# The router's exponentials as a power of e on GpSimd, in a four-stage layer kernel

### What is the reference?

```python
# stage 1: gated grouped convolution with an inner layer norm and a small MLP
x = _layernorm(x + _L0_attn_ref(x, ...), axis=-1)
# stage 2: mixture of experts, 8 experts, top 2
def _route(x2d, gate_w, num_experts, top_k):
    scores = jax.nn.softmax((x2d @ gate_w.T).astype(jnp.float32), axis=1)
    top_scores, sel = jax.lax.top_k(scores, top_k)
    ...
# per expert: h = silu(xe @ w1[e]) * (xe @ w3[e]);  out = out + h @ w2[e]
x = _layernorm(x + _L0_ffn_ref(x, ...), axis=-1)
# stage 3: attention with exponential features;  stage 4: a gated MLP of four matmuls
x = _layernorm(x + _L1_attn_ref(x, ...), axis=-1)
x = _layernorm(x + _L1_ffn_ref(x, ...), axis=-1)
return x
```

### What was edited?

The tile `natural` is filled once with e (a sixth memset, which the wait counts). The exponentials leave ScalarE's program, and with them the one-element SiLU behind each. On GpSimd they become `natural ** below`, a tensor_tensor with the operation pow on 128x16 elements: in route step i between the roots of batch i-1 and the later half of the scatters of batch i-4. For batches 5 to 7 they stand between halves of the remaining scatters.

```diff
-MEMSETS = 5
+MEMSETS = 6
...
+        natural = sb("natural", [P, TILES, EXPERTS])
...
+            pool.memset(natural[:, :, :], math.e).then_inc(wt["memset"], 1)
...
+            def exps_of(b):
+                if live(b, BATCHES):
+                    pool.wait_ge(g0["below"], b + 1)
+                    wait(pool, g0["score"], b)
+                    nc.gpsimd.tensor_tensor(exps[:, :, :], natural[:, :, :], below[:, :, :], ALU.pow).then_inc(g0["exps"], 1)
+
             def route_step(i):
                 norm_root(i - 1)
+                exps_of(i - 3)
                 scatter_some(i - 4, range(2, 4))
                 first_root(i - 2)
                 scatter_some(i - 3, range(0, 2))
...
             norm_root(7)
+            exps_of(5)
             scatter_some(4, range(2, 4))
             first_root(6)
             first_root(7)
-            scatter_some(5, range(0, 4))
-            for b in (6, 7):
-                scatter_some(b, range(0, 4))
+            scatter_some(5, range(0, 2))
+            exps_of(6)
+            scatter_some(5, range(2, 4))
+            scatter_some(6, range(0, 2))
+            exps_of(7)
+            scatter_some(6, range(2, 4))
+            scatter_some(7, range(0, 4))
...
-            def exps_of(b):
-                if live(b, BATCHES):
-                    act.wait_ge(g0["below"], b + 1)
-                    wait(act, g0["score"], b)
-                    nc.scalar.activation(exps[:, :, :], below[:, :, :], ACT.Exp).then_inc(g0["exps"], 1)
...
-                if live(i - 3, BATCHES):
-                    exps_of(i - 3)
-                    nc.scalar.activation(touched[:, :], ones[:, 0:1], ACT.Silu)
...
-            exps_of(5)
             high_row(2)
             x1_of(6)
-            exps_of(6)
...
             high_row(5)
-            exps_of(7)
             gate_row(4)
```

More of the change, by code:

```diff
@@ L1 @@
+import math
 import numpy as np
```

### Where does the old version spend its time?

The page is one execution under the profiler, slowest core; times in us unless marked ns, Lnnn a source line. Parts: engine busy times, 40 slices in busy tenths (PEclk is TensorE's granted clock), DMA queues, the critical chain, the costliest instruction groups (busy, mean ns, idle before and its releaser), DMA issues.

```text
span 362.4 us, 8518 instructions
## 1 busy us (share of the span) xinstructions
PE 323.3 (89%) x2540; PEld 295.4 (82%) x2540; DVE 262.1 (72%) x857; ACT 209.8 (58%) x430; POOL 174.0 (48%) x234
## 2 busy tenths in 40 slices
PE   3699999976889999999967999999998999999990
PEld 1588989865869998998866788888787999999990
DVE  2558988876875588587863889977895777666831
ACT  2345777646534554554456887787566767767330
POOL 1013577864467448964787765654011433234200
PEclk9899999999899999999998999999999999999997
DMA  8990001121145525223304000000000000000001
GB/s 259 427 396 10 17 30 33 37 62 37 53 95 148 172 58 177 60 58 93 102 23 132 0 2 2 1 3 0 3 2 1 2 16 15 14 14 1 14 16 33
DMA packets 17034, 23.71 MB, mean 65 GB/s; under 512 B 3425, under 2 KB 14177, under 8 KB 16209
## 3 DMA queue, kind: packets, MB, share of 16 engines
q1 hardware_dynamic: 13712, 17.97, 15.4%
q0 software_dynamic: 2272, 4.69, 3.9%
q10 hardware_dynamic: 1008, 0.53, 0.5%
HBM read 17.45 MB, written 6.73 MB: 67 GB/s over the span
## 4 chain that ended last, share of the span: by engine, by line
PE 53%; DVE 12%; issue 5%; POOL 4%; ACT 2%; POOLq 0%; DVEq 0%
PE ps L1964 9%; PE ps L1965 8%; PE ps L1601 6%; PE ps L1603 5%; PE ps L1602 5%; PE ps L1801 4%; PE ps L1909 3%; PE ps L2027 3%; PE ps L1924 2%; PE ps L1790 2%; DVE sb_stage L1312 2%; ACT sb_stage L737 2%; POOL sb_w_lo L581 1%; PE ps L1936 1%; DVE sb_x_in L1491 1%
## 5 line engine op out<-in xcount | busy, mean ns | idle before, releaser
L1964 PE MATMUL ps<-sb_w_hi,sb_fh_hi 128*128 128x256 f32 x256 | 61.2, 283 | 1.2 <-DVE sb_w_lo L916 0.6
L1965 PE MATMUL ps<-sb_w_lo,sb_fh_hi 128*128 128x256 f32 x256 | 59.8, 278 | 0.0
L1964 PEld LDWEIGHTS ps<-sb_w_hi,sb_fh_hi 128*128 128x128 f32 x256 | 48.2, 188 | 2.4 <-issue 1.1
L1965 PEld LDWEIGHTS ps<-sb_w_lo,sb_fh_hi 128*128 128x128 f32 x256 | 48.2, 188 | 0.0
L461 POOL DMA_INDIRECT routed<-sb_rows_of,sb_row x32 | 32.3, 1011 | 15.8 <-issue 10.2
L609 POOL TENSOR_TENSOR sb_w_lo<-sb_x_in,sb_w_hi 128x256 fp32r<-128x256 f32 x24 | 17.5, 755 | 35.0 <-DVE sb_w_hi L1537 35.0
L1601 PE MATMUL ps<-sb_w_hi,sb_rT_hi 128*128 x78 | 29.3, 376 | 5.4 <-ACT sb_stage L737 2.6
L1801 PE MATMUL ps<-sb_w,sb_stage 128*128 x234 | 32.9, 277 | 0.8 <-ACT sb_stage L743 0.8
L560 POOL DMA_INDIRECT answers<-sb_stage x24 | 25.1, 1048 | 12.2 <-issue 9.1
L581 POOL TENSOR_TENSOR sb_w_lo<-sb_x_in,sb_w_hi 128x512 fp32r<-128x512 f32 x16 | 20.7, 1293 | 19.7 <-DVE sb_w_hi L1398 19.6
L1801 PEld LDWEIGHTS ps<-sb_w,sb_stage 128*128 128x128 f32 x234 | 29.1, 191 | 1.1 <-issue 1.0
(11 more groups left out here) (304 smaller groups left out, 1040.5 us busy)
## 6 DMA issues: line engine op xcount, KB each, us to landing
sb_stage<-in_w SPq DMA_DIRECT2D x2, 1408.0 KB, 13.9
sb_stage<-routed SPq DMA_DIRECT2D x24, 65.0 KB, 2.5
sb_w<-in_w SPq DMA_DIRECT2D x1, 1536.0 KB, 18.5
sb_x_in<-in_x_tok SPq DMA_DIRECT2D x1, 1024.0 KB, 9.6
sb_x_in<-in_ff_h SPq DMA_DIRECT2D x1, 1024.0 KB, 5.5
sb_xT_in<-in_ff_h SPq DMA_DIRECT2D x1, 1024.0 KB, 4.9
sb_got_first<-answers SPq DMA_DIRECT2D x4, 256.0 KB, 3.7
sb_w<-answers SPq DMA_DIRECT2D x4, 256.0 KB, 3.5
```

Source lines behind the costliest of these rows:

```text
L1964: mm(dst, w_hi, x_hi, start=start, stop=False)
L1965: last = mm(dst, w_hi, x_lo, start=False, stop=stop and exact)
```

### What were the times without the change?

| | before |
|---|---|
| median of 3 runs | 363.54 us (360.82 to 367.46) |
| the profiled execution | 364.16 us, span 362.4 us |
| mean granted TensorE clock | 0.979 |
| PE busy | 323.3 us (89%) |
| VectorE (DVE) busy | 262.1 us (72%) |
| ScalarE (ACT) busy | 209.8 us (58%) |
| GpSimd (POOL) busy | 174.0 us (48%) |

### Faster or slower?

Run time went up by 4.1%.

The changed kernel takes 377.97 us (median of 10 runs, 375.46 to 379.8) against 363.53 us before. The ratio is 1.0409, with a 95% interval of 1.0372 to 1.0445: 14.4 us slower. The forecast was 365 us in a range of 359 to 377.

What follows compares the result with a forecast made beforehand. The prediction took TensorE to set the pace of the steps for batches 0 to 4, with GpSimd overrunning it once the pow is added. From 363.53 us, 4.5 us lost and 3 won gave 365 us, range 359 to 377.

Steps and rivals of the forecast that it cites:

- The bound of the steps: While batches 0 to 4 are routed, TensorE is busy 8.37 and 8.67 of 8.70 us per step, so ScalarE's loads shorten nothing.
- The cost of the pow: GpSimd's pow at 128x16: about 1 us if mostly start-up, 4.3 us if by columns; middle cost of 2.5 us likeliest.
- The loss per step: Routing batches 0 to 4: with a 2.5 us pow GpSimd overruns by 0.9 us a step, about 4.5 us over five.
- the roots in the queue: In GpSimd's order the norms' roots queue behind the exponentials, for which VectorE also waits; no size given.
- the 1.6 us to spare: GpSimd has some 7.1 us of work per 8.7 us step; a 1 us pow fits, ending the kernel 2 to 4 us earlier.
- The gain behind the steps: Where routing meets the first expert tiles, 82 to 91 us, dropping table loads of batches 5 to 7 wins 2 to 4 us.
- its price per load: Table loads on ScalarE: 1.28 us each, two per exponential.
- The way to the other side: Pow by columns: GpSimd needs 11.4 us per step, five steps lose 13.5 us, about 2 won later: 375 us.

### Why was the prediction wrong?

The main cause of the 14.4 us: one pow on 128x16 elements takes 2.90 us, and GpSimd, which runs its program in order, has no room for it in the five steps of the convolution in which the exponentials of batches 0 to 4 are taken. The same kernel with an addition of 0.22 us in the place of the pow took 365.6 us instead of 378.0 (ratio to the kernel before 1.002, 0.9978 to 1.0062). The kernel before, with such a pow added on GpSimd whose result nobody reads, took 379.9 us. With the pow for the first five batches alone it took 378.7 us. So the cost is GpSimd's time, not who takes the exponential, and it falls where stage 1 still runs.

**The bound of the steps: right.** The prediction said that TensorE sets the pace before, with ScalarE's table loads hidden. TensorE was busy 40.12 of the five steps' 41.18 us, and with the router's 14 reloads of ScalarE's function tables taken out of the kernel before, they took 41.17 us.

**The cost of the pow: the spread was right, the middle a little low.** The prediction had 1 us if it were start-up, 4.3 us if it went by columns, and took 2.5 us. The runs show both parts: 0.72 us at 128x2 (the roots), 1.01 at 128x4 and 2.90 at 128x16, which is about 0.4 us and 0.157 us for each column. An addition took 0.20 us at 128x2 and 0.22 at 128x16, so nearly all of its time is a cost that does not go by columns. The Trainium skill, in "GPSIMD Engine Reference", section "3.1 Elementwise — side-by-side cycle accounting", has two software dispatch hops for an instruction of GpSimd, where VectorE, whose dispatch it puts at about 156 ns, has one. The 0.20 us agree with a GpSimd cost above that figure, but no run here parts the dispatch from the work.

**The loss per step: the term that failed.** The prediction compared GpSimd's load in a step, 7.1 + 2.5 us, with a pace of 8.7 us and got 0.9 us per step, 4.5 us in all. Measured were 12.1 us over the five steps (53.32 us after, 41.18 before), 2.4 us each. The 7.6 us between come from four terms:
- The pow's length was 2.9 us and not 2.5: 5 x 0.4 = 2 us more.
- The pace before was 41.18 / 5 = 8.24 us. The 8.7 was the width of the stretches that the prediction read, and not a measured step: 2.3 us more.
- GpSimd's own count came out lower: busy 43.64 us and 5.0 us of issue before its scatters are 9.7 us per step, against the 10.0 that the prediction's terms give with the true pow: 1.4 us less. With these three, a full GpSimd makes 7.5 us of loss (43.64 + 5.0 - 41.18).
- The rest, 4.7 us (53.32 - 43.64 - 5.0), is time in which GpSimd was neither busy nor issuing a scatter. The prediction named the roots in the queue and put no price on them. Of this time GpSimd waited 2.1 us for the logits' result. VectorE waited 9.9 us for roots that stood behind the pow and two scatters in GpSimd's order, where it had waited 1.4 us before, and TensorE waited for VectorE. With the root moved ahead of the scatters, the five steps took 49.67 us and the kernel 375.5 us.

Not all of the 3.7 us between those two kernels need be the order. In the changed kernel TensorE had no work from 50 to 52 us, and from 54 to 60 us its granted clock was 0.50, the lower level of 1.2 GHz. The step from 55.43 to 67.06 us took 11.63 us, with TensorE busy 11.12 of it; with the root moved the same step took 9.94 us at a clock of 1.00. So 1.7 us of the difference lie there, and how they divide between order and clock is not shown.

A queue also costs before it is full. The prediction said that a pow of 1 us fits in the 1.6 us to spare, and that the kernel would then end earlier. With a pow on 128x4 elements, 1.01 us long, GpSimd was busy 35.19 of 44.83 us, and still the five steps were 2.3 us longer than with the addition. The kernel took 367.4 us (ratio 1.0068, 1.0028 to 1.0108) and was not faster than before. The likely reason is that the spare time lies where the engine waits for its input, while what others wait for comes later by the pow's length: VectorE's wait for the roots was 3.9 us with the addition and 6.1 us with this pow.

**The gain behind the steps: about 1 us, not 3.** The prediction counted 2 to 4 us for the reloads of batches 5 to 7, as the chain of waits ran through one of them. With the router's 14 reloads out (18 us of ScalarE), the kernel before took 362.3 us, ratio 0.998 (0.9939 to 1.0022), and the trace shows 1.2 us less behind the five steps. The load on the chain was real (1.28 us at 88.23 us), though it stands behind the exponential of batch 6 and not, as the prediction took it, of batch 5. Without the reloads the last exponential came 2.0 us earlier, counted from the end of the five steps (17.81 us instead of 19.79), and 0.8 us of that was lost again by the attention stage. Whether VectorE's load took it back, as the prediction expected, was not tried. In the changed kernel the whole stretch behind the five steps grew by 2.5 us instead of winning 3. On its price per load the trace agrees with a part of what the Trainium skill says: "ScalarE: Activation LUTs", section "What ACT_TABLE_LOAD costs", has 1283 ns for the load and another 1380 ns of drain. The load took 1283 ns here, but the exponential ended at 88.22 us, the load began at 88.23 and the next activation at 89.53, so no drain is seen, and 1.3 us is the cost of this switch.

**The way to the other side: right in its mechanism, near in its number by luck.** The prediction gave 375 us, if the pow went by columns and GpSimd overran TensorE's pace by 2.7 us per step, and a chance of 0.38 to slower by over 2%. GpSimd did overrun the pace, and the time came 3 us beyond it. The parts were wrong in ways that offset: a pow of 4.3 us instead of 2.9, a pace of 8.7 us instead of 8.24, nothing for idle time, and 2 us of gain.

What stays open: the stretch from batch 7's inner norm to the attention stage grew by 2.5 us (133.26 to 135.76). The pows in it are not the reason, as with pows for batches 0 to 4 and additions there it took 136.39 us (90.23 to 226.62 us of that trace). With additions in all eight places it took 134.50 us, 1.2 us more than before (133.26), so in that trace about half of the growth is there without a pow. Whether the lower granted clock (0.86 instead of 0.91 in its first part) or the later scatters of batches 3 and 4 cause it was not tried.

### What carries over to other kernels?

Before an instruction moves to an engine with a low busy share, count that engine's load in the stage where it lands (here 70% of the five steps, while the page of the profile said 48%), by the pace of that stage, and include its issue gaps. Then see who waits for what stands behind the new instruction in its program: short results that others need at once, as the roots here, pay for a long neighbour, here even below a full engine. What the move frees on the other engine is worth only what that engine holds up in the end: 18 us of table reloads were worth about 1 us.

### What did the runs show of the hardware?

- A pow on GpSimd took 0.72 us at 128x2, 1.01 at 128x4 and 2.90 at 128x16, where an addition took 0.20 at 128x2 and 0.22 at 128x16. An exponential on ScalarE took 0.22 us at 128x16.
- The pow of e to the e and that of e to the logits less their largest took the same 2.90 us at 128x16.
- With the pow, TensorE had gaps in steps where it had none. After 50 to 52 us, in which it had no work, its granted clock was 0.50 (1.2 GHz) from 54 to 60 us. Over the five steps the clock was 0.92 instead of 1.00, and TensorE's busy time rose from 40.12 to 42.50 us. In the run with the root moved forward it had gaps too (busy 40.10 of 49.67 us), and the clock stayed at 1.00.
- In the kernel before, a ScalarE table load took 1283 ns, began 0.01 us behind the end of an exponential, and the next activation began 0.02 us behind the load.
